# The high digit's mask of a pick: from a mask matmul and a maximum to a 0/1 product and a sum on VectorE

## Chip, cores and metric

One NeuronCore of one Trainium2 chip. The metric is the device time of one execution in microseconds (us); lower is better. Kernel before: 9692.38 us, median of 3 runs (9691.24 to 9697.79).

## The reference, cut to what matters

```
x1  = layernorm(x + L0(x))                    # 12,500 nodes, 64 features
out = layernorm(x1 + L1(x1, edge features))

L0: h = x @ W_lin + b_lin
    h = tanh(mean_over_edges(h[src]) @ W1_agg + h @ W1_root + b1)     # 16 features
    tanh(mean_over_edges(h[src]) @ W2_agg + h @ W2_root + b2)
```

There are 400,000 edges (`src`, `dst`), sorted by `dst`. Each half of L0 needs, for every edge, the 16 features of node `src`, added up by `dst`. These two passes over all edges are the phases that the change touches. L1, a third pass with a gate for each edge, isn't touched.

## The kernel before, in words

**Blocks.** The edges are cut into 125 blocks of 128 partitions x 25 slots. `pick_phase` (L494 on) runs once for each half of L0, tiles `e1` and `e2`, 125 blocks each, 250 in all. In each block 15 slots are gathered by GpSimd (POOL), one indirect DMA for each slot (L556, 15 a block). The other 10 slots (`SEL`) are *picked* on chip.

**A pick.** A node's number is split into three digits: a partition (0 to 127), a low digit (0 to 3, `HI2`) and a high digit (0 to 24, `HI1`). The table of all nodes lies in SBUF as `split_sb`, each value in two parts. For each of the ten slots:
- ScalarE makes one-hots of partition and low digit, `low_hot` (L577 four times, then L581).
- TensorE multiplies them with the table: 4 low digits x 2 parts = 8 matmuls of 400 columns into one PSUM bank (L611). The bank then holds, for each edge, 25 candidates x 16 features, one candidate for each high digit.
- VectorE has made one-hots of the high digit by column, `hi_hot` (L656, from `hi_in`, a row of digits that a DMA spreads over the partitions). A ninth matmul (L614) adds -2^126 to the 24 wrong candidates.
- VectorE reduces the bank over the 25 candidates with a maximum (`take`, L663), reading straight from PSUM.

The slots go in four groups of 3, 2, 3 and 2 (`SIZE`), groups 0 and 2 in PSUM banks 0 to 2, groups 1 and 3 in banks 3 and 4. `pick_taken` frees the banks of a group for the group after next.

**Adding up.** The ten picked rows are split into three bf16 parts (`parts`, L669 to L675: `msgs_made`). VectorE makes one-hots of `dst` within a window of 128 nodes (`make_hot`, L683, half 0 of 13 slots, half 1 of 12) and TensorE adds 25 matmuls (L629). A visit of one window ends with VectorE's addition to `acc` (L709). Most blocks need one visit, the later ones two, a few three.

**Order of the engines.** All orders are written out by hand; n is the block.
- TensorE: group 0 of block n+1; the visits of block n; groups 1, 2 and 3 of block n+1.
- VectorE: `make_hot(0)` for block n; take group 3 of n; its `hi_hot`; `parts`; for each visit `make_hot(1)`, `make_hot(0)` for the next window, the addition; then takes 0, 1 and 2 of block n+1, each followed by the `hi_hot` of a group of block n+2.
- POOL: waits for `block_used`, then the 15 gathers. Four message buffers let it run ahead.
- SyncE: for block n+2 a row `key_in` and a row `hi_in` (L525, L527), then the indices.

The setup (L253 to L475) makes the digits on VectorE (L426 to L446), turns both on TensorE (L371, 20 transposes), copies them (L344) and stores them to `sel_dram`.

Of the kernel before, what the change touches and what calls it, by code (L numbers as in the profile page):

```python
# [71 lines left out]
BIG = 2.0 ** 126  # L72
assert HI1 * HI2 >= NW and PICK <= 512

def gnn_kernel(nc, x, xw, src, dst, edge, W_linT, b_lin, W1_agg, W1_root, b1, W2_parts, W2_diag, WnT, bn, We1T, be1,
               We2T, be2, WcT, bc, WpT, bp, out):
    ctx = ExitStack()
    with ctx:
# [13 lines left out]
        sel_dram = nc.dram_tensor("sel_dram", (NB, 2 * SEL * P), F16).ap()  # L92
# [74 lines left out]
        hi_key = sb("hi_key", [P, 1])  # L167
        others = sb("others", [P, HI1, H], F32R)
        others_f = hot[0][:, :, :].rearrange("p j w -> p (j w)")[:, 0:PICK].rearrange("p (a f) -> p a f", f=H)
# [62 lines left out]
        def table_rows(dve, v, a, b, made):  # L232
# [19 lines left out]
        sel_digit = [hot[d][:, :, :].rearrange("p j w -> p (j w)")[:, 0:SB].rearrange("p (j n) -> p j n", n=NB)  # L252
                     for d in range(2)]  # L253
# [4 lines left out]
        sel_row = tiles.enter_context(nc.sbuf_tensor("sel_row", [NB, 2 * SEL * P], F16))  # L258
        sel_q = tiles.enter_context(nc.sbuf_tensor("sel_q", [P, SEL, NB], F32))
        sel_a_i = tiles.enter_context(nc.sbuf_tensor("sel_a_i", [P, SEL, NB], I32))  # L260
# [5 lines left out]
        with nc.Block() as block:  # L266
# [18 lines left out]
            @block.gpsimd  # L285
            def _(pool):
                pool.memset(ident[:, :], 0.0)
                pool.memset(upto[:, :], 1.0)
                pool.memset(ones_row[:, :], 1.0)
                pool.memset(ones_blk[:, :], 1.0)  # L290
                pool.memset(ones_all[:, :], 1.0)
                pool.memset(we1_2[:, :], 0.0)
                pool.memset(we2_2[:, :], 0.0)
                pool.memset(wn_2[:, :], 0.0)
                pool.iota(node_off_i[:, :], pattern=[[-P, HI2]], base=0, channel_multiplier=-1)
                pool.iota(iota_i[:, :], pattern=[[1, WIN]], base=0, channel_multiplier=0)
# [11 lines left out]
                pool.memset(others_f, -BIG)  # L308
                pool.drain()
                pool.affine_select(out=others_f, in_=others_f, compare_op=ALU.is_ge, fill=0.0,  # L310
                                   base=HI1 - 1, pattern=[[0, HI1], [0, H]], channel_multiplier=-1)
                pool.drain()
# [4 lines left out]
                pool.affine_select(out=add_parts[:, H:H + 1], in_=add_parts[:, H:H + 1], compare_op=ALU.not_equal,  # L317
                                   fill=1.0, base=-ONES, pattern=[[0, 1]], channel_multiplier=1)
                pool.drain()
                pool.affine_select(out=others_f, in_=others_f, compare_op=ALU.not_equal,  # L320
                                   fill=0.0, base=0, pattern=[[-1, HI1], [0, H]],
                                   channel_multiplier=1).then_inc(consts, 1)
                pool.drain()
                pool.wait_ge(a_psum, 7)
                pool.memset(acc[:, :], 0.0)

            @block.scalar
            def _(act):
# [13 lines left out]
                for k in range(0, 2 * SEL, 4):  # L342
                    w = min(4, 2 * SEL - k) * P
                    last = act.copy(sel_row[:, k * P:k * P + w], bank[k // 4][0:NB, 0:w])  # L344
# [3 lines left out]
            def _(pe):  # L348
# [21 lines left out]
                for k in range(2 * SEL):  # L370
                    last = pe.transpose(bank[k // 4][0:NB, (k % 4) * P:(k % 4 + 1) * P],  # L371
                                        sel_digit[k // SEL][:, k % SEL, :], ident[:, :])
# [18 lines left out]
            def _(dve):  # L391
# [4 lines left out]
                dve.tensor_scalar(hi_key[:, :], node_off_i[:, 0:1], -1.0, None, ALU.mult)  # L396
# [7 lines left out]
                dve.tensor_copy(others[:, :, :], others_f)  # L404
                dve.tensor_scalar(split_sb[:, NQ:, :].rearrange("p a c -> p (a c)"), others_f[:, 0:4, :]
                                  .rearrange("p a f -> p (a f)"), 0.0, None, ALU.mult)
# [26 lines left out]
                dve.tensor_copy(sel_digit[0], sel_p_i.rearrange("p (n j) -> p j n", j=SEL))  # L433
                dve.drain()
                dve.scalar_tensor_tensor(sel_q[:, :, :], sel_digit[0], -float(NQ), sel_q[:, :, :], ALU.mult, ALU.add)
# [5 lines left out]
                dve.tensor_copy(sel_digit[1], sel_a_i[:, :, :])  # L441
                dve.drain()
                dve.scalar_tensor_tensor(sel_q[:, :, :], sel_digit[1], -float(HI2), sel_q[:, :, :], ALU.mult, ALU.add)
                dve.drain()
                dve.scalar_tensor_tensor(sel_digit[0], sel_q[:, :, :], float(P), sel_digit[0], ALU.mult, ALU.add)
# [41 lines left out]
        def pick_phase(tag, table, buf, hots, tiles):  # L487
# [6 lines left out]
            hi_in = [tiles.enter_context(nc.sbuf_tensor(f"{tag}_hi_in{u}", [P, SEL * P], F16)) for u in range(2)]  # L494
            hi_hot = [tiles.enter_context(nc.sbuf_tensor(f"{tag}_hi_hot{gr}", [P, SIZE[gr] * P], F32R)) for gr in range(NGR)]
# [10 lines left out]
            hi_made = sem(f"{tag}_hi_made")  # L506
# [14 lines left out]
            with nc.Block() as block:  # L521
                @block.sync
                def _(sp):
                    def keys(n, u):
                        sp.dma_start(key_in[u][:, :], sel_dram[bass.ds(n, 1), 0:SEL * P].to_broadcast([P, SEL * P])  # L525
                                     ).then_inc(keys_in[u], 16)
                        sp.dma_start(hi_in[u][:, :], sel_dram[bass.ds(n, 1), SEL * P:].to_broadcast([P, SEL * P])  # L527
                                     ).then_inc(keys_in[u], 16)

                    def body(n, g, u):  # L530
                        if inside(n + 2):
                            sp.wait_ge(low_made, NGR * n + NGR)
                            sp.wait_ge(hi_made, NGR * n + NGR)
# [34 lines left out]
                def _(act):  # L568
                    def low_hots(gr, n, turn, u):
                        es = slice(AT[gr] * P, (AT[gr] + SIZE[gr]) * P)  # L570
                        off = key_off[:, :, 0:SIZE[gr] * P]
                        if gr == 0:
                            act.wait_ge(keys_in[u], 32 * turn)
# [23 lines left out]
                def _(pe):  # L597
# [4 lines left out]
                    def pick(gr, n):  # L602
                        pe.wait_ge(low_made, NGR * n + gr + 1)
                        pe.wait_ge(hi_made, NGR * n + gr + 1)
                        pe.wait_ge(pick_taken, NGR * n + gr + 1)
                        for k in range(SIZE[gr]):
                            e = slice(k * P, (k + 1) * P)
                            o = bank[BANK0[gr] + k][:, 0:PICK]
                            for h in range(HI2):
                                for part in range(2):  # L610
                                    pe.matmul(o, low_hot[gr][:, h, e],  # L611
                                              split_sb[:, h:HI1 * HI2:HI2, part * H:(part + 1) * H],
                                              start=(h == 0 and part == 0), stop=False)
                            last = pe.matmul(o, hi_hot[gr][:, e], others[:, :, :], start=False, stop=True)  # L614
# [36 lines left out]
                def _(dve):  # L651
                    def high_hots(gr, turn, u):
                        es = slice(AT[gr] * P, (AT[gr] + SIZE[gr]) * P)
                        if gr == 0:
                            dve.wait_ge(keys_in[u], 32 * turn)
                        dve.tensor_scalar(hi_hot[gr][:, :], hi_in[u][:, es], hi_key[:, :], None,  # L656
                                          ALU.is_equal).then_inc(hi_made, 1)

                    def take(gr, n):
                        dve.wait_ge(pick_psum, NGR * n + gr + 1)  # L660
                        found = banks[:, BANK0[gr] * 512:(BANK0[gr] + SIZE[gr]) * 512].rearrange(
                            "p (s c) -> p s c", c=512)[:, :, 0:PICK].rearrange("p s (a f) -> p s f a", f=H)
                        dve.tensor_reduce(picked[:, AT[gr]:AT[gr] + SIZE[gr], :], found, AX.X,  # L663
                                          ALU.max).then_inc(pick_taken, 1)
# [24 lines left out]
                    def body(n, g, u):  # L689
                        since, to, first = windows(dve, n, True)  # L690
                        make_hot(0, n, 0, since + 1)
                        take(3, n)
                        if inside(n + 1):
                            high_hots(3, turn_of(g, u + 1), (u + 1) % 2)
# [27 lines left out]
                    for gr in range(NGR):  # L722
                        high_hots(gr, 1, 0)
                    for gr in range(3):
                        take(gr, 0)
                        high_hots(gr, 1, 1)
# [734 lines left out]
```

## Time and profile before

| what | value |
|---|---|
| median of 3 runs | 9692.38 us |
| profiled execution | 9696.15 us |
| its span, first to last instruction | 9693.3 us |
| TensorE clock granted, mean | 0.890 of full |
| busy: TensorE, VectorE, ScalarE, POOL | 78%, 60%, 52%, 70% |

The profiled execution is 3.8 us above the median, 0.04%, and its span lies 2.9 us under its own time. PE is TensorE's matmuls and PEld its weight loads, which overlap them; DVE is VectorE, ACT ScalarE, SP SyncE. "[0.57 <-PE banks L629]" behind a row says that the engine was idle for 0.57 us before it and that PE's line 629 ended this. "issue" means that nothing which the profile shows was waited for.

### The profile page before, as it was taken

To read this page: it belongs to the slowest core of one execution; us is meant where nothing else is said; L and a number is where in the kernel's file an instruction comes from. 1 tells how busy PE (TensorE), PEld (TensorE's weight loads), DVE (VectorE), ACT (ScalarE), POOL (GpSimd) and SP (SyncE) were. 2 spreads that over 40 slices of the span, in tenths; PEclk is the share of its full clock that TensorE was granted. 3 is DMA by queue.
4 is the path that set the end of the run, shared out by engine and by line. 5 is a ranking of instruction groups with operands and counts; after the bars stand their busy time and mean duration, and the time that the engine had idled before them with its cause. 6 is when DMAs were issued, how large, how long until landed. Compare 5 with 4: busy or idle time off the path is not lost. (4 is left out here: it accounts for less than half of the span.)

```text
span 9693.3 us, 151724 instructions
## 1 busy us (share of the span) xinstructions
PE 7603.3 (78%) x46748; PEld 6946.7 (72%) x46749; DVE 5772.5 (60%) x6867; ACT 5078.8 (52%) x8646; POOL 6807.1 (70%) x6956
## 2 busy tenths in 40 slices
PE   6999999888889999998988755555555555666676
PEld 6999999888889999998888644444444444555554
DVE  4666677777756666666667544444444444555555
ACT  3666666555546666665555344444444444444443
POOL 4777777766637777777666377777777777777774
PEclk9999999999979999999999777777777777888887
DMA  3121221111112122221111022222222222222221
GB/s 76 47 48 49 49 49 46 42 39 38 38 32 49 49 49 48 46 49 40 38 38 38 31 53 50 53 49 53 49 53 49 53 49 53 49 53 49 53 49 35
DMA packets 391376, 455.55 MB, mean 47 GB/s; under 512 B 196464, under 2 KB 258631, under 8 KB 390804
## 3 DMA queue, kind: packets, MB, share of 16 engines
q0 software_dynamic: 220000, 164.28, 10.0%
q1 hardware_dynamic: 169378, 290.04, 9.6%
q10 hardware_dynamic: 1938, 0.49, 0.0%
q8 instruction: 31, 0.51, 0.0%
q14 instruction: 29, 0.24, 0.0%
HBM read 444.03 MB, written 10.27 MB: 47 GB/s over the span
## 5 line engine op out<-in xcount | busy, mean ns | idle before, releaser
L611 PE MATMUL banks<-split_sb,e_low_hot 128*128 128x400 f32 x20000 | 4286.6, 358 | 39.5 <-ACT e_low_hot L581 39.5
L611 PEld LDWEIGHTS banks<-split_sb,e_low_hot 128*128 128x128 f32 x20000 | 3799.3, 192 | 84.3 <-ACT e_low_hot L581 40.0
L817 POOL DMA_INDIRECT big<-hn_table,src_i x3125 | 3098.5, 992 | 954.0 <-issue 950.5
L556 POOL DMA_INDIRECT big<-p_table,src_i x1875 | 1808.2, 964 | 750.2 <-issue 557.9
L556 POOL DMA_INDIRECT big<-h_table,src_i x1875 | 1809.5, 965 | 732.0 <-issue 555.7
L581 ACT ACTIVATE e_low_hot<-e_key_off 128x1536 fp32r<-128x1536 f16 x1000 | 1272.1, 1272 | 1857.9 <-PE banks L614 1826.8
L577 ACT ACTIVATE e_key_off<-e_key_in,node_off 128x384 f16<-128x384 f16 (+1 forms) x4000 | 1920.9, 551 | 114.0 <-DMA e_hi_in<-sel_dram 32.3
L683 DVE SCALAR_TENSOR_TENSOR hot<-dst_f,win_base,banks 128x1536 bf16<-128x1536 f32 (+1 forms) x934 | 1762.5, 1895 | 308.6 <-issue 186.5
L663 DVE TENSOR_REDUCE picked<-banks 128x48 f32<-128x1200 f32 x1000 | 1194.2, 1194 | 1208.8 <-PE banks L614 1206.0
L851 PE MATMUL banks<-e_wide,we 128*128 128x512 f32 x1000 | 615.6, 728 | 1122.1 <-DVE e_wide L956 1072.9
L914 ACT COPY e_wide<-banks 128x512 f32<-128x512 f32 x500 | 240.7, 507 | 2071.3 <-PE banks L835 2071.3
L972 DVE SCALAR_TENSOR_TENSOR hot<-dst_f,win_base,banks 128x1664 f32<-128x1664 f32 (+1 forms) x467 | 875.4, 1897 | 708.8 <-PE banks L873 657.6
L851 PEld LDWEIGHTS banks<-e_wide,we 128*128 128x128 f32 x1000 | 216.9, 257 | 1218.3 <-issue 1184.9
L873 PEld LDWEIGHTS banks<-hot,big 128*64 128x64 f32 x8550 | 932.3, 137 | 214.8 <-issue 189.1
L873 PE MATMUL banks<-hot,big 128*64 128x128 f32 x8550 | 972.7, 274 | 128.4 <-issue 73.2
L858 PE MATMUL banks<-we,e_wide 128*128 128x128 f32 x3250 | 594.5, 359 | 420.4 <-DVE e_wide L949 420.3
L984 DVE SCALAR_TENSOR_TENSOR big<-e_wide,big 128x1600 f32<-128x1600 f32 x125 | 228.2, 1826 | 1107.5 <-DMA big<-hn_table,src_i 1105.6
L858 PEld LDWEIGHTS banks<-we,e_wide 128*128 128x128 f32 x3250 | 552.0, 264 | 464.7 <-DVE e_wide L949 462.4
L614 PE MATMUL banks<-others,e_hi_hot 128*128 128x400 f32 x2500 | 866.5, 347 | 0.0
L629 PE MATMUL banks<-hot,big 128*64 128x128 bf16 x8550 | 601.9, 226 | 243.0 <-DVE acc L709 153.2
L629 PEld LDWEIGHTS banks<-hot,big 128*64 128x64 bf16 x8550 | 516.3, 114 | 354.6 <-DVE hot L683 268.3
L908 ACT ACTIVATE e_wide<-e_wide 128x512 f32<-128x512 f32 x1000 | 549.5, 549 | 68.1
(191 smaller groups left out, 4695.5 us busy)
## 6 DMA issues: line engine op xcount, KB each, us to landing
e_wide<-in_edge SPq DMA_DIRECT2D x125, 800.0 KB, 4.6
e_key_in<-sel_dram SPq DMA_DIRECT2D x250, 320.0 KB
e_hi_in<-sel_dram SPq DMA_DIRECT2D x250, 320.0 KB
big<-hn_table,src_i POOLq DMA_INDIRECT x3125, 2.5
big<-p_table,src_i POOLq DMA_INDIRECT x1875
big<-h_table,src_i POOLq DMA_INDIRECT x1875
src_i<-in_src SPq DMA_DIRECT2D x375, 12.5 KB, 1.7
x<-in_x SPq DMA_DIRECT2D x1, 3136.0 KB, 11.2
```

The costliest lines, as they stand in the source:

```text
L556: pool.indirect_dma_start(buf[u][:, j, 0:ROW0], None, table, bass.IndirectOffsetOnAxis(ap=src_i[u][:, j:j + 1], axis=0),).then_inc(gathere ...
L577: act.activation(off[:, h, :], key_in[u][:, es], ACT.Abs, bias=node_off[:, h:h + 1])
L581: act.activation(low_hot[gr][:, :, :], off, ACT.Relu, bias=1.0, scale=-1.0).then_inc(low_made, 1)
L611: pe.matmul(o, low_hot[gr][:, h, e], split_sb[:, h:HI1 * HI2:HI2, part * H:(part + 1) * H], start=(h == 0 and part == 0), stop=False)
L614: last = pe.matmul(o, hi_hot[gr][:, e], others[:, :, :], start=False, stop=True)
L629: last = pe.matmul(sums[0:ROW0, 0:WIN], buf[u][:, j, :], hots[h][:, j - a, :], start=(j == 0), stop=(j == SLOTS - 1))
L663: dve.tensor_reduce(picked[:, AT[gr]:AT[gr] + SIZE[gr], :], found, AX.X, ALU.max).then_inc(pick_taken, 1)
L683: dve.scalar_tensor_tensor(hots[h], d.unsqueeze(2).to_broadcast([P, b - a, WIN]), win_base[:, bass.ds(window, 1)], iota_ps.unsqueeze(1).to ...
L817: pool.indirect_dma_start(buf[u][:, j, 0:F], None, table, bass.IndirectOffsetOnAxis(ap=src_i[u][:, j:j + 1], axis=0),).then_inc(gathered[u ...
L858: last = pe.matmul(pZ[q][:, (k - a) * P:(k - a + 1) * P], s1[:, k * P:(k + 1) * P], we2_2[:, :], start=True, stop=True)
L873: last = pe.matmul(sums[0:F, 0:WIN], buf[u][:, j, 0:F], hots[h][:, j - a, :], start=(j == 0), stop=(j == SLOTS - 1))
L972: dve.scalar_tensor_tensor(hots[h], d.unsqueeze(2).to_broadcast([P, b - a, WIN]), win_base[:, bass.ds(window, 1)], iota_ps.unsqueeze(1).to ...
```

## The change

The ninth matmul, `others`, `hi_hot`, `hi_in` and `hi_key` go. The high digits stay where they are made, by edge on the partitions, in `sel_hi`. Once a block VectorE makes `high`, a 0/1 value for each of the 10 slots x 25 digits. `take` multiplies the PSUM banks by it into an SBUF tile `masked` (the product frees the banks), drains, and reduces `masked` over the 25 candidates with a sum. In the reduction the candidate is the innermost index, 16 elements (64 bytes) apart, as it was in PSUM before.

```diff
-            hi_in = [... f"{tag}_hi_in{u}", [P, SEL * P], F16)) for u in range(2)]
-            hi_hot = [... f"{tag}_hi_hot{gr}", [P, SIZE[gr] * P], F32R)) for gr in range(NGR)]
+            high = [... f"{tag}_high{u}", [P, SEL, HI1], F32)) for u in range(2)]
+            masked = [... f"{tag}_masked{u}", [P, max(SIZE), PICK], F32)) for u in range(2)]
...
-                        sp.dma_start(key_in[u][:, :], sel_dram[bass.ds(n, 1), 0:SEL * P].to_broadcast([P, SEL * P])
-                                     ).then_inc(keys_in[u], 16)
-                        sp.dma_start(hi_in[u][:, :], sel_dram[bass.ds(n, 1), SEL * P:].to_broadcast([P, SEL * P])
+                        sp.dma_start(key_in[u][:, :], sel_dram[bass.ds(n, 1), :].to_broadcast([P, SEL * P])
                                      ).then_inc(keys_in[u], 16)
...
                         pe.wait_ge(low_made, NGR * n + gr + 1)
-                        pe.wait_ge(hi_made, NGR * n + gr + 1)
                         pe.wait_ge(pick_taken, NGR * n + gr + 1)
...
-                            last = pe.matmul(o, hi_hot[gr][:, e], others[:, :, :], start=False, stop=True)
...
-                    def high_hots(gr, turn, u):
-                        es = slice(AT[gr] * P, (AT[gr] + SIZE[gr]) * P)
-                        if gr == 0:
-                            dve.wait_ge(keys_in[u], 32 * turn)
-                        dve.tensor_scalar(hi_hot[gr][:, :], hi_in[u][:, es], hi_key[:, :], None,
-                                          ALU.is_equal).then_inc(hi_made, 1)
+                    def high_hots(n, u):
+                        dve.tensor_tensor(high[u % 2][:, :, :],
+                                          sel_hi[:, bass.ds(n, 1), :].rearrange("p o j -> p (o j)").unsqueeze(2)
+                                          .to_broadcast([P, SEL, HI1]),
+                                          iota_row[:, 0:HI1].unsqueeze(1).to_broadcast([P, SEL, HI1]), ALU.is_equal)
+                        dve.drain()
...
-                        found = ... .rearrange("p s (a f) -> p s f a", f=H)
-                        dve.tensor_reduce(picked[:, AT[gr]:AT[gr] + SIZE[gr], :], found, AX.X,
-                                          ALU.max).then_inc(pick_taken, 1)
+                        found = ... .rearrange("p s (a f) -> p s a f", f=H)
+                        mine = high[u % 2][:, AT[gr]:AT[gr] + SIZE[gr], :].unsqueeze(3).to_broadcast(
+                            [P, SIZE[gr], HI1, H])
+                        dve.tensor_tensor(m.rearrange("p s (a f) -> p s a f", f=H), found, mine,
+                                          ALU.mult).then_inc(pick_taken, 1)
+                        dve.drain()
+                        dve.tensor_reduce(picked[:, AT[gr]:AT[gr] + SIZE[gr], :],
+                                          m.rearrange("p s (a f) -> p s f a", f=H), AX.X, ALU.add)
...
                         if inside(n + 1):
+                            high_hots(n + 1, u + 1)
                             for gr in range(3):
-                                take(gr, n + 1)
-                                if inside(n + 2):
-                                    high_hots(gr, turn_of(g, u + 2), u % 2)
+                                take(gr, n + 1, u + 1)
```

In the setup the tile of -2^126 (POOL, L308 to L322) and its copy (L404) go, ten of the twenty transposes and two of the five copies at L344 go, and `sel_dram` halves. The high digit is written in the order `p n j`, so that the instructions which touch it there step over 10 elements (40 bytes).

## Rows read from the trace of the kernel before

**Rows 1.** The page: busy time by engine over the span

```profile
PE 7603.3 (78%) x46748; PEld 6946.7 (72%) x46749; DVE 5772.5 (60%) x6867; ACT 5078.8 (52%) x8646; POOL 6807.1 (70%) x6956
```

**Rows 2.** Busy time by stretch: length, five engines, clock, DMA share, GB/s

```profile
500.00:750.00 250.00, 249.47 (x1540) 242.44 (x1539) 173.87 (x216) 169.31 (x265) 189.85 (x198) 1.00 0.21 50
...
2250.00:2500.00 250.00, 223.18 (x1469) 214.21 (x1468) 176.00 (x198) 130.82 (x205) 151.14 (x157) 0.95 0.17 39
```

**Rows 3.** Who waited for whom: POOL from 300 to 1500 us

```profile
POOL big L556 <- issue: 286.7, 941, 0.3
POOL big L556 <- DVEq L710: 1.8, 6, 0.3
```

**Rows 4.** Groups of instructions over the span

```profile
L614 PE MATMUL banks<-others,e_hi_hot 128*128 128x400 f32 x2500 | 866.5, 347 | 0.0
L709 DVE TENSOR_TENSOR acc<-acc,banks 64x128 f32 x342 | 93.3, 273 | 0.0
```

**Rows 5.** PE in order of time: one pick, a two-visit block, a slowed pick

```profile
1508.36 1.68 PE L611 MATMUL banks<-split_sb,e_low_hot 128*128 128x400 f32 x8
1509.87 0.34 PE L614 MATMUL banks<-others,e_hi_hot 128*128 128x400 f32 x1
1510.05 1.67 PE L611 MATMUL banks<-split_sb,e_low_hot 128*128 128x400 f32 x8
...
2226.88 1.58 PE L629 MATMUL banks<-hot,big 128*64 128x128 bf16 x25
2230.22 0.91 PE L629 MATMUL banks<-hot,big 128*64 128x128 bf16 x13 [1.76 <-DVE acc L709]
2231.86 0.86 PE L629 MATMUL banks<-hot,big 128*64 128x128 bf16 x12 [0.73 <-DVE hot L683]
2232.65 1.78 PE L611 MATMUL banks<-split_sb,e_low_hot 128*128 128x400 f32 x8
...
2207.56 3.04 PE L611 MATMUL banks<-split_sb,e_low_hot 128*128 128x400 f32 x8
```

**Rows 6.** VectorE in order of time: one block with one visit

```profile
1506.46 1.39 DVE L663 TENSOR_REDUCE picked<-banks 128x48 f32<-128x1200 f32 x1
...
1508.55 0.99 DVE L663 TENSOR_REDUCE picked<-banks 128x32 f32<-128x800 f32 x1 [0.37 <-PE banks L614]
1509.46 0.35 DVE L656 TENSOR_SCALAR e_hi_hot<-e_hi_in,hi_key 128x256 fp32r<-128x256 f16 x1
1513.65 1.41 DVE L663 TENSOR_REDUCE picked<-banks 128x48 f32<-128x1200 f32 x1 [3.85 <-PE banks L614]
1514.98 0.52 DVE L656 TENSOR_SCALAR e_hi_hot<-e_hi_in,hi_key 128x384 fp32r<-128x384 f16 x1
1516.44 1.95 DVE L683 SCALAR_TENSOR_TENSOR hot<-dst_f,win_base,banks 128x1664 bf16<-128x1664 f32 x1 [0.94 <-issue]
1518.30 0.98 DVE L663 TENSOR_REDUCE picked<-banks 128x32 f32<-128x800 f32 x1
...
1519.64 0.24 DVE L669 CAST big<-picked 128x160 bf16<-128x160 f32 x1
...
1521.13 1.81 DVE L683 SCALAR_TENSOR_TENSOR hot<-dst_f,win_base,banks 128x1536 bf16<-128x1536 f32 x1
1523.39 1.95 DVE L683 SCALAR_TENSOR_TENSOR hot<-dst_f,win_base,banks 128x1664 bf16<-128x1664 f32 x1 [0.45 <-PE banks L629]
...
1525.45 1.39 DVE L663 TENSOR_REDUCE picked<-banks 128x48 f32<-128x1200 f32 x1
```

**Rows 7.** VectorE's groups, shapes kept apart

```profile
L663 DVE TENSOR_REDUCE picked<-banks 128x48 f32<-128x1200 f32 x500 | 700.7, 1401 | 978.6 <-PE banks L614 975.9
...
L1073 DVE TENSOR_TENSOR mean<-banks,inv_deg 128x480 f32<-128x480 f32 x3 | 2.0, 657 | 0.2
...
L431 DVE CAST sel_q<-big 128x1250 f32<-128x1250 int32 x1 | 1.3, 1264 | 0.0
...
L441 DVE CAST hot<-sel_a_i 128x1250 f32<-128x1250 int32 x1 | 0.8, 814 | 0.1
```

More of the change, by code:

```diff
@@ L251, in gnn_kernel @@
         sel_p_i = big[:, 1, 0:SB].bitcast(I32)
-        sel_digit = [hot[d][:, :, :].rearrange("p j w -> p (j w)")[:, 0:SB].rearrange("p (j n) -> p j n", n=NB)
-                     for d in range(2)]
+        sel_a_i = sel_p_i.rearrange("p (j n) -> p j n", n=NB)
+        sel_low = hot[0][:, :, :].rearrange("p j w -> p (j w)")[:, 0:SB].rearrange("p (j n) -> p j n", n=NB)
+        sel_high = sel_hi[:, :, :].rearrange("p n j -> p j n")
         assert SB <= SLOTS * F
@@ L307, in _ @@
                 pool.wait_ge(iotas, 2)
[L308 to L312, printed above, removed]
                 for part in (HI, MID, LO):
@@ L317, in _ @@
                 pool.affine_select(out=add_parts[:, H:H + 1], in_=add_parts[:, H:H + 1], compare_op=ALU.not_equal,
[L318 to L322, printed above, removed]
+                                   fill=1.0, base=-ONES, pattern=[[0, 1]], channel_multiplier=1).then_inc(consts, 1)
                 pool.drain()
@@ L341, in _ @@
                 act.wait_ge(sel_turned, 1)
-                for k in range(0, 2 * SEL, 4):
-                    w = min(4, 2 * SEL - k) * P
+                for k in range(0, SEL, 4):
+                    w = min(4, SEL - k) * P
                     last = act.copy(sel_row[:, k * P:k * P + w], bank[k // 4][0:NB, 0:w])
@@ L369, in _ @@
                 pe.wait_ge(sel_digits, 1)
-                for k in range(2 * SEL):
-                    last = pe.transpose(bank[k // 4][0:NB, (k % 4) * P:(k % 4 + 1) * P],
-                                        sel_digit[k // SEL][:, k % SEL, :], ident[:, :])
+                for k in range(SEL):
+                    last = pe.transpose(bank[k // 4][0:NB, (k % 4) * P:(k % 4 + 1) * P], sel_low[:, k, :], ident[:, :])
                 last.then_inc(sel_turned, 1)
@@ L432, in _ @@
                 dve.drain()
[L433 removed]
+                dve.tensor_copy(sel_low, sel_p_i.rearrange("p (n j) -> p j n", j=SEL))
                 dve.drain()
[L435 removed]
+                dve.scalar_tensor_tensor(sel_q[:, :, :], sel_low, -float(NQ), sel_q[:, :, :], ALU.mult, ALU.add)
                 dve.drain()
@@ L493, in pick_phase @@
             key_off = tiles.enter_context(nc.sbuf_tensor(f"{tag}_key_off", [P, HI2, max(SIZE) * P], F16))
-            hi_in = [tiles.enter_context(nc.sbuf_tensor(f"{tag}_hi_in{u}", [P, SEL * P], F16)) for u in range(2)]
-            hi_hot = [tiles.enter_context(nc.sbuf_tensor(f"{tag}_hi_hot{gr}", [P, SIZE[gr] * P], F32R)) for gr in range(NGR)]
+            high = [tiles.enter_context(nc.sbuf_tensor(f"{tag}_high{u}", [P, SEL, HI1], F32)) for u in range(2)]
+            masked = [tiles.enter_context(nc.sbuf_tensor(f"{tag}_masked{u}", [P, max(SIZE), PICK], F32)) for u in range(2)]
             key_in = [tiles.enter_context(nc.sbuf_tensor(f"{tag}_key_in{u}", [P, SEL * P], F16)) for u in range(2)]
@@ L610, in pick @@
                                 for part in range(2):
-                                    pe.matmul(o, low_hot[gr][:, h, e],
-                                              split_sb[:, h:HI1 * HI2:HI2, part * H:(part + 1) * H],
-                                              start=(h == 0 and part == 0), stop=False)
-                            last = pe.matmul(o, hi_hot[gr][:, e], others[:, :, :], start=False, stop=True)
+                                    last = pe.matmul(o, low_hot[gr][:, h, e],
+                                                     split_sb[:, h:HI1 * HI2:HI2, part * H:(part + 1) * H],
+                                                     start=(h == 0 and part == 0), stop=(h == HI2 - 1 and part == 1))
                         last.then_inc(pick_psum, 1)
@@ L691, in body @@
                         make_hot(0, n, 0, since + 1)
-                        take(3, n)
-                        if inside(n + 1):
-                            high_hots(3, turn_of(g, u + 1), (u + 1) % 2)
+                        take(3, n, u)
                         parts(u)
@@ L721, in _ @@
                     dve.sem_inc(pick_taken, 2)
-                    for gr in range(NGR):
-                        high_hots(gr, 1, 0)
+                    high_hots(0, 0)
                     for gr in range(3):
-                        take(gr, 0)
-                        high_hots(gr, 1, 1)
+                        take(gr, 0, 0)
                     with dve.Fori(0, turns) as g:
```

33 lines of the change are left out of this document (13 added, 20 removed).

## The prediction

> **What bounds the kernel now.** The page's busy shares come first [rows 1]: no engine is over 78%, so no share names a bound; it has to be read by stage. The table of stretches does that [rows 2]. In the pick phases there are two kinds of stretch. In the first, blocks with one visit, POOL issues 198 gathers in 250 us; at 15 a block that is 18.94 us a block. In the second, blocks with two visits, it issues 157: 23.9 us a block. PE is busy for 249 of 250 us in the first, which looks like the bound, but the list of waits says otherwise [rows 3]: over 1200 us POOL waited for "issue" alone, 0.3 us before each gather, and for VectorE's release of a buffer for 1.8 us. An engine that never waits for another sets the pace, so **POOL bounds the one-visit blocks**. PE is close behind: a pick takes 1.69 us, start to start [rows 5], ten take 16.9, the add-up 1.6, together 18.5 and some tenths of changeovers. In two-visit blocks PE and VectorE bound each other: PE's add-up runs from 2226.88 to 2232.65, 5.77 us, with waits of 1.76 us (the addition) and 0.73 us (the second window's one-hots) inside [rows 5]; 5.77 and 16.9 and 0.3 of changeovers are 23.0. The other 0.9 us of the 23.9 is the clock: it was granted at 0.95 there and 1.00 in the first stretch [rows 2], which is time at the lower of the two levels (1.2 instead of 2.4 GHz), and eight matmuls took 3.04 us instead of 1.68 in such a spell [rows 5]. The engine had been idle for the two waits just before.
>
> There are 342 additions to `acc` in 250 blocks [rows 4], so 92 visits beyond the first: I count 158 blocks of one visit and 92 of two.
>
> **What goes on PE.** 2500 matmuls, one of nine in each pick [rows 4]. Pick time falls to 8/9 of 1.69, 1.50 us, so 1.9 us a block. In one-visit blocks that buys nothing: POOL still needs 18.94. In two-visit blocks it is worth up to 1.9 us, if VectorE keeps up. That is the question.
>
> **VectorE's work in a block.** I take the one-visit block from 1506.46 to 1525.45 [rows 6], 18.99 us. Its idle times are 0.37, 3.85, 0.94 and 0.45, so 13.38 us is work, start to start. The four takes with the one-hots behind them, which go, are 1.72 (1506.46 to 1508.55, less 0.37), 1.26 (1508.55 to the end at 1509.81), 1.85 (1513.65 to 1515.50) and 1.34 (1518.30 to 1519.64): 6.17 us.
>
> In come, for each group, a product, a drain and a sum:
> - The product. The nearest row has the same form, PSUM times a value repeated over 16 features (L1073) [rows 7]: 480 elements in 657 ns, 0.157 us and 1.04 ns an element. So 1200 elements take 1.41 us and 800 take 0.99.
> - The sum. The present maximum takes 1401 ns for 1200 elements at a step of 64 bytes, also 1.04 ns each (L663) [rows 7], but from PSUM. No row shows a sum at such a step in SBUF. The nearest is L431: 1250 elements read from SBUF at a step of 40 bytes took 1264 ns where the contiguous L441 took 814 [rows 7]. L441 moves two elements at a time: 625 steps at 1.04 ns and 0.163 us. With the same fixed part L431 took 1.76 ns a step. **Bounds**: 1.04 ns an element from below (a sum writes one value for 25 read, and PSUM's step was free), 2.48 from above (the excess of 0.72 doubled, if two streams side by side hid half of it). I take 1.76, since L431 reads the same memory in the same manner: 2.27 us for 1200, 1.56 for 800.
> - A drain costs some 0.08 us after an instruction, and without one the next starts 0.08 early [rows 6]; they cancel within a take. A wide take is 3.68 us and a narrow one 2.55, all four 12.46.
> - `high` once a block: 250 elements, 0.42 us, and a drain: 0.50.
>
> 12.96 in, 6.17 out: +6.79. The loads of the loop's bounds (0.94 "issue") now pass behind the last sum and cost nothing; if they do not, they add up to 0.9. **VectorE's chain is 13.38 + 6.79 = 20.2 us**, above POOL's 18.94. A further visit adds 3.8 (1.73 for half 1, 2.06 from 1523.39 to 1525.45), so 24.0.
>
> *What a page says.* The Trainium skill, "Vector Engine (DVE) Microarchitecture Reference", section 5.2, has a port at full rate only while it reads adjacent pairs of words: a source that hops on every element ran at 1.73 ns, steps of 24 words at 2.50, while one one-source stream alternating between two regions kept the full rate. L431 agrees with the first figure; by the 2.50 the total would be the upper bound's, about 10,610, by the third the fast rival's, 9,627; no row here has a step of 16 words in SBUF.
>
> **The loop through PE.** Count from the end of `parts`. PE adds half 0, waits for half 1's one-hots at 1.81, ends at 2.7, picks five slots for groups 1 and 2 by 10.2. VectorE has done one-hots, addition, `high` and takes 0 and 1 by 10.5, then needs group 2. PE is there 0.3 us earlier, so VectorE alone bounds. PE now idles 3.4 us a block (20.2 less 15.0, 1.6 and 0.2), in two pieces around the start of the add-up, more than the 2.5 us that came before the slow spells above. I charge the same 0.9 us a block less 0.3 to 0.4 of slack: 0.5.
>
> **Everything else.** `hi_in`'s DMAs (250 of 320 KB, queued by SP, which only feeds the keys) go from behind a load that nobody waited for; covered by the two-block lead, and nothing is queued behind them but the next indices. PE's wait for `hi_made` goes; `pick_taken` comes now from the product, as long as the old maximum. ScalarE's one-hots wait for PE and have slack. In the setup ten transposes, two copies and the -2^126 tile go, four instructions get a step of 40 bytes (0.45 us each as in L431 against L441, up to 1 for those of two inputs): a few us either way, 0 taken, 5 as bound.
>
> **The sum.** One visit: 20.2 + 0.5 - 18.94 = +1.76, times 158 = +278 us. Two visits: 24.0 + 0.5 - 23.9 = +0.6, times 92 = +55. The profiled execution took 9696; 9696 + 333 = **10,029**, say 10,030. It lies 4 us over the median, which I neglect. Of the 333, 125 are the clock.
>
> **Rivals.**
> 1. *The sum costs more*, up to 2.48 ns: takes 4.54 and 3.13, VectorE's chain 23.1, slack enough to swallow the clock's share. 158 x 4.1 + 92 x 2.9 = +918: 10,614. For: 64 bytes is a power of two, where 40 is not. Against: L431. Chance 22%, for 10,200 to 10,614.
> 2. *Faster: the sum reads at full rate.* Takes 2.81 and 1.98, chain 17.3. The loop through PE then decides: 10.2, take 2.81, `make_hot` and a changeover 1.96, take 1.98, `parts` 1.5, 18.5 in all, under POOL's 18.94: one-visit blocks stay as they are. With two visits PE reaches 14.0 instead of 10.2: 22.3, and 0.9 of clock, 23.2 against 23.9. 92 x 0.75 = -69: 9,627. It decides where the sum costs under about 1.3 ns an element. For: the PSUM maximum at this very step. Against: L431. Chance 25%.
> 3. *Full rate, but the clock falls in one-visit blocks too*: PE idles 2 us around each add-up. Half of 0.9 is beyond the slack: 158 x 0.4 = +63, total 9,690 to 9,760. 8%.
> 4. *The change does not do what it says*, for instance PE still paces itself by something unseen: no change, 9,696. 3%.
>
> **How the numbers follow.** The forecast, 1.76 ns or near it, has 42%, with its own range of 9,900 to 10,200. The range of all goes from 9,620 to 10,600. A measurement of this kernel can tell 0.2%, 19 us, from no change. Faster 0.25 (rival 2); same 0.07 (rival 4 and half of 3); slower 0.68.
>
> **What would show it.** The sum over 1200 elements at 2.27 us is right; 1.40 makes it rival 2, 2.7 or more rival 1. The product at 1.41. POOL's waits for L710 in the one-visit stretch should fill from 1.8 us to over 100; if they stay empty, I am wrong about the bound. Gathers in 250 us: 181 instead of 198, and 153 instead of 157. PE's granted clock under 1.00 in one-visit stretches; if it holds, 9,900 is nearer. Outside the two pick phases nothing should move.

## The result, and the profile after

The changed kernel takes 10479.85 us (median of 8 runs, 10465.01 to 10501.21) where the kernel before takes 9693.36 us (median of 8): ratio 1.0813, 95% interval 1.0801 to 1.0825. It is slower by 786 us, 8.1%. The forecast was 10,030, slower by 333. The direction was right, and the time lies within the range of all cases (9,620 to 10,600), but outside the forecast's own range (9,900 to 10,200): the size was off by a factor of 2.4. The profiled execution took 10503.66 us.

The page's busy shares, beside [rows 1]:

```profile
PE 7739.4 (74%) x44238; PEld 6999.2 (67%) x44239; DVE 7469.8 (71%) x7115; ACT 5078.7 (48%) x8644; POOL 6786.1 (65%) x6953
```

VectorE is busy for 1697 us more, PE has 2510 matmuls fewer (2500 of the mask, ten of the setup) and is yet busy for 136 us more: its matmuls got slower. A matmul of the add-up takes 286 ns on the average where it took 226, and one of a pick 373 where it took 358 (L591 here, L611 before). The add-up's group before and after:

```profile
L629 PE MATMUL banks<-hot,big 128*64 128x128 bf16 x8550 | 601.9, 226 | 243.0 <-DVE acc L709 153.2 <-DVE hot L683 73.7 <-issue 11.8
L608 PE MATMUL banks<-hot,big 128*64 128x128 bf16 x8550 | 916.7, 286 | 939.3 <-issue 722.1 <-DVE hot L669 152.3 <-DVE acc L693 64.0
```

The table of stretches, beside [rows 2], has the reason in its clock column:

```profile
500.00:750.00 250.00, 215.14 (x1194) 206.18 (x1193) 222.53 (x190) 145.99 (x230) 162.94 (x171) 0.90 0.13 26
...
2250.00:2500.00 250.00, 208.19 (x1193) 196.84 (x1192) 215.87 (x182) 118.19 (x186) 132.57 (x139) 0.82 0.10 21
```

The granted clock is 0.90 in the one-visit stretch, where it was 1.00, and 0.82 in the two-visit one, where it was 0.95. POOL makes 171 gathers in the first stretch and 139 in the second, where the forecast had 181 and 153. VectorE, at 89% busy, has become the engine with the least slack. The waits from 300 to 1500 us, beside [rows 3], say the same: POOL now waits for VectorE's release, and VectorE at times for picks.

```profile
POOL big L537 <- DVEq L694: 163.4, 48, 4.7
...
DVE e_masked L646 <- PE banks L591: 54.5, 53, 1.9
```

VectorE's groups, shapes kept apart, beside [rows 7]: the sum (L649) and the product (L646).

```profile
L649 DVE TENSOR_REDUCE picked<-e_masked 128x48 f32<-128x1200 f32 x500 | 1144.7, 2289 | 45.8
...
L649 DVE TENSOR_REDUCE picked<-e_masked 128x32 f32<-128x800 f32 x500 | 781.6, 1563 | 45.7
...
L646 DVE TENSOR_TENSOR e_masked<-banks,e_high 128x1200 f32<-128x1200 f32 x500 | 703.7, 1407 | 391.8 <-PE banks L591 350.7 <-issue 39.4
...
L646 DVE TENSOR_TENSOR e_masked<-banks,e_high 128x800 f32<-128x800 f32 x500 | 492.5, 985 | 25.8 <-PE banks L591 22.6
```

The sum takes 2289 and 1563 ns, forecast 2.27 and 1.56; the product 1407 and 985, forecast 1.41 and 0.99. So the times of the new instructions were right. One block in order of time, beside [rows 6]:

```profile
1512.95 1.41 DVE L646 TENSOR_TENSOR e_masked<-banks,e_high 128x1200 f32<-128x1200 f32 x1 [0.16 <-issue]
1514.45 2.32 DVE L649 TENSOR_REDUCE picked<-e_masked 128x48 f32<-128x1200 f32 x1
1516.67 1.00 DVE L646 TENSOR_TENSOR e_masked<-banks,e_high 128x800 f32<-128x800 f32 x1
...
1519.41 1.41 DVE L646 TENSOR_TENSOR e_masked<-banks,e_high 128x1200 f32<-128x1200 f32 x1
...
1523.27 1.95 DVE L669 SCALAR_TENSOR_TENSOR hot<-dst_f,win_base,banks 128x1664 bf16<-128x1664 f32 x1
...
1533.91 1.41 DVE L646 TENSOR_TENSOR e_masked<-banks,e_high 128x1200 f32<-128x1200 f32 x1 [0.16 <-issue]
...
1541.51 1.41 DVE L646 TENSOR_TENSOR e_masked<-banks,e_high 128x1200 f32<-128x1200 f32 x1 [1.20 <-PE banks L591]
```

From 1512.95 to 1533.91 VectorE never waits for PE: 20.96 us. I call this its bare chain, the length of a block by VectorE's own instructions and drains alone. In the next block it waits 1.20 us ahead of the take of group 2. PE's rows of the same blocks:

```profile
1511.57 15.35 PE L591 MATMUL banks<-split_sb,e_low_hot 128*128 128x400 f32 x80
1529.86 0.91 PE L608 MATMUL banks<-hot,big 128*64 128x128 bf16 x13 [2.95 <-issue]
1531.42 1.01 PE L608 MATMUL banks<-hot,big 128*64 128x128 bf16 x12 [0.66 <-DVE hot L669]
1532.36 16.65 PE L591 MATMUL banks<-split_sb,e_low_hot 128*128 128x400 f32 x80
```

PE idles for 2.95 and 0.66 us around the add-up, and the 80 matmuls behind it take 16.65 us instead of 15.35: part of them ran at the lower clock level. The two L608 rows are the halves of the add-up.

**Blocks.** In all tables below a block is counted in the trace from the start of the last instruction of `parts` to the next such start, and grouped by the additions to `acc` in between. Over both pick phases there are 158 with one visit, 90 with two and none with three; the last block of each phase, also of two visits, has no next start. That is the prediction's count of 158 and 92, and the "few three" of the kernel's description don't occur. Means: 18.9 and 23.9 us before, 22.1 and 27.1 after. 158 x 3.24 and 90 x 3.25 are 804 us. The third phase starts 804.9 us later (first gather of L798 at 6344.17, of L817 at 5539.24 before), and the two spans differ by 808.6 us, so the whole difference lies in the pick phases, to within 4 us.

### The profile page after: what moved, and what is told of

It is laid out like the page before. It is cut to its first block and busy times, and to the rows that moved or that the text cites. A ratio compares the mean times of both kernels' runs of the same rounds, so it can differ in the third digit from the quotient of the medians.

```text
span 10501.9 us, 147354 instructions
## 1 busy us (share of the span) xinstructions
PE 7739.4 (74%) x44238; PEld 6999.2 (67%) x44239; DVE 7469.8 (71%) x7115; ACT 5078.7 (48%) x8644; POOL 6786.1 (65%) x6953
## 5 line engine op out<-in xcount | busy, mean ns | idle before, releaser
L591 PE MATMUL banks<-split_sb,e_low_hot 128*128 128x400 f32 x20000 | 4161.2, 373 | 37.5 <-ACT e_low_hot L562 37.5
L591 PEld LDWEIGHTS banks<-split_sb,e_low_hot 128*128 128x128 f32 x20000 | 4048.0, 205 | 104.8 <-issue 42.4
L798 POOL DMA_INDIRECT big<-hn_table,src_i x3125 | 3101.2, 992 | 954.0 <-issue 951.4
L649 DVE TENSOR_REDUCE picked<-e_masked 128x48 f32<-128x1200 f32 x1000 | 1926.4, 1926 | 91.4
L669 DVE SCALAR_TENSOR_TENSOR hot<-dst_f,win_base,banks 128x1536 bf16<-128x1536 f32 (+1 forms) x934 | 1749.1, 1896 | 113.5 <-issue 58.0
L608 PE MATMUL banks<-hot,big 128*64 128x128 bf16 x8550 | 916.7, 286 | 939.3 <-issue 722.1
L608 PEld LDWEIGHTS banks<-hot,big 128*64 128x64 bf16 x8550 | 768.6, 152 | 1115.9 <-issue 808.9
L646 DVE TENSOR_TENSOR e_masked<-banks,e_high 128x1200 f32<-128x1200 f32 x1000 | 1196.2, 1196 | 417.5 <-PE banks L591 373.3
L839 PE MATMUL banks<-we,e_wide 128*128 128x128 f32 x3250 | 623.9, 372 | 419.0 <-DVE e_wide L930 418.5
L839 PEld LDWEIGHTS banks<-we,e_wide 128*128 128x128 f32 x3250 | 578.9, 275 | 463.5 <-DVE e_wide L930 460.6
```

The costliest lines, as they stand in the source:

```text
L591: last = pe.matmul(o, low_hot[gr][:, h, e], split_sb[:, h:HI1 * HI2:HI2, part * H:(part + 1) * H], start=(h == 0 and part == 0), stop=(h = ...
L608: last = pe.matmul(sums[0:ROW0, 0:WIN], buf[u][:, j, :], hots[h][:, j - a, :], start=(j == 0), stop=(j == SLOTS - 1))
L646: dve.tensor_tensor(m.rearrange("p s (a f) -> p s a f", f=H), found, mine, ALU.mult).then_inc(pick_taken, 1)
L649: dve.tensor_reduce(picked[:, AT[gr]:AT[gr] + SIZE[gr], :], m.rearrange("p s (a f) -> p s f a", f=H), AX.X, ALU.add)
L669: dve.scalar_tensor_tensor(hots[h], d.unsqueeze(2).to_broadcast([P, b - a, WIN]), win_base[:, bass.ds(window, 1)], iota_ps.unsqueeze(1).to ...
L798: pool.indirect_dma_start(buf[u][:, j, 0:F], None, table, bass.IndirectOffsetOnAxis(ap=src_i[u][:, j:j + 1], axis=0),).then_inc(gathered[u ...
```

## The experiments

Ahead of each experiment two explanations were written down, Theory A and Theory B, with what each would measure. The kernel before ran beside every experiment; its medians there are 9690 to 9698 us, and ratios are to the one beside. Of e5, e6 and e8 there is a single run each.

| kernel | time, us | one visit, us | two visits, us | clock, 500 to 1500 us | clock, 2000 to 2400 us |
|---|---|---|---|---|---|
| before | 9693 | 18.9 | 23.9 | 1.00 | 0.95 |
| changed | 10480 | 22.1 | 27.1 | 0.89 | 0.82 |
| e1_feature_major | 10208 | 20.9 | 25.8 | 0.93 | 0.84 |
| e2_filled_pe | 10146 | 20.8 | 25.4 | 1.00 | 0.95 |
| e3_no_mask_matmul | 9544 | 18.9 | 22.3 | 0.97 | 0.96 |
| e4_hots_ahead | 9696 | 19.2 | 23.3 | 1.00 | 0.94 |
| e5_feature_major_filled | 9996 | 20.3 | 24.7 | 1.00 | 0.97 |
| e6_step_24_words | 11479 | 26.4 | 30.4 | 0.83 | 0.82 |
| e7_loads_hidden | 9597 | 18.8 | 22.9 | 1.00 | 0.94 |
| e8_order_alone | 10063 | 20.7 | 24.8 | 0.95 | 0.89 |

### e3_no_mask_matmul: PE's part alone

On the kernel before; it leaves the masking out, so that its output isn't the reference's.

```diff
-                            last = pe.matmul(o, hi_hot[gr][:, e], others[:, :, :], start=False, stop=True)
...
+                                                     start=(h == 0 and part == 0), stop=(h == HI2 - 1 and part == 1))
```

> The kernel before, without the ninth matmul of each pick (L614), and with VectorE's work untouched: the wrong candidates aren't masked, so the maximum is over all 25. It shows what PE's part of the change is worth alone. Theory A (POOL bounds the one-visit blocks at 18.94 us): these stay at 18.9, the two-visit blocks go from 23.9 to 22.0 to 22.6, total 9,520 to 9,620. Theory B (PE bounds both): 1.7 us less in every block, total 9,270 to 9,320.

Measured: 9543.71 us, ratio 0.9849 (0.9833 to 0.9865). One-visit blocks stay at 18.9 us, two-visit ones go from 23.9 to 22.3. From 300 to 1500 us POOL's waits are still nearly all its own:

```profile
POOL big L556 <- issue: 280.7, 921, 0.3
...
POOL big L556 <- DVEq L709: 7.9, 26, 0.3
...
PE banks L628 <- DMA big<-p_table,src_i: 93.7, 61, 2.2
```

Theory A holds, and the last line shows it most directly: with its work shortened, PE waits for the gathers themselves, 1.3 us in each one-visit block. POOL bounds these blocks, and all that the removed matmul can give is 146 us. PE was no less full before (idle for 0.06 us in a one-visit block), so its own rows could not have decided between the two. PE's work here fell by 1.7 us a block in 158 blocks for nothing.

### e2_filled_pe: the clock's share

```diff
+                    def fill():
+                        flat = split_sb[:, :, :].rearrange("p a c -> p (a c)")
+                        for _ in range(14):
+                            pe.matmul(bank[5][:, 0:PICK], flat[:, 0:P], split_sb[:, 0:HI1 * HI2:HI2, 0:H],
+                                      start=True, stop=True)
...
                             pick(0, n + 1)
+                        fill()
                         add_up(n, g, u)
```

> The changed kernel, with 14 matmuls of 400 columns into PSUM bank 5, which nobody reads, between the pick of group 0 and the add-up, where PE idles some 2.9 us a block. It only adds work to PE. Theory A (PE's idle time lowers the clock, the slowed picks then make VectorE wait some 1.4 us a block at L646): the granted clock goes from 0.90 and 0.82 in the pick stretches to 0.97 or more, VectorE's waits for picks go under 100 us in all, blocks at 21.0 and 25.2 us, total 10,050 to 10,200. Theory B (the clock costs nothing, VectorE's own chain is all): 10,480 or slower, since the fill delays the add-up.

Measured: 10146.01 us, ratio 1.0471 (1.0454 to 1.0489), 334 us less than the changed kernel, for 3500 matmuls *more* on PE (14 in each of 250 blocks). The stretches, and PE in one block:

```profile
500.00:1500.00 1000.00, 957.96 (x5708) 911.62 (x5706) 947.15 (x817) 613.71 (x960) 701.29 (x729) 1.00 0.13 28
2000.00:2400.00 400.00, 356.45 (x2266) 337.69 (x2264) 369.87 (x315) 204.55 (x320) 227.76 (x238) 0.95 0.11 23
```

```profile
1203.51 2.79 PE L599 MATMUL banks<-split_sb 128*128 128x400 f32 x14
1206.38 0.91 PE L614 MATMUL banks<-hot,big 128*64 128x128 bf16 x13
1207.94 0.86 PE L614 MATMUL banks<-hot,big 128*64 128x128 bf16 x12 [0.66 <-DVE hot L676]
1208.73 15.54 PE L591 MATMUL banks<-split_sb,e_low_hot 128*128 128x400 f32 x80
```

The fill takes the place of the idle time and the clock is at 1.00 in one-visit stretches; in two-visit ones it comes to 0.95 only, under the 0.97 that Theory A wanted. VectorE's waits for picks over the span, in the changed kernel and here:

```profile
DVE e_masked L646 <- PE banks L591: 373.3, 315, 15.9
DVE e_masked L653 <- PE banks L591: 92.2, 69, 14.7
```

Theory A holds in the rest: of the 786 us some 334 came with the lower clock. What is left in a one-visit block, 20.8 us, is VectorE's chain: it waits for no pick there. In a two-visit one it still waits 0.67 us for picks, and the chain is 24.7.

### e1_feature_major: the step

```diff
-                            "p (s c) -> p s c", c=512)[:, :, 0:PICK].rearrange("p s (a f) -> p s a f", f=H)
-                        mine = high[u % 2][:, AT[gr]:AT[gr] + SIZE[gr], :].unsqueeze(3).to_broadcast(
-                            [P, SIZE[gr], HI1, H])
+                            "p (s c) -> p s c", c=512)[:, :, 0:PICK].rearrange("p s (a f) -> p s f a", f=H)
+                        mine = high[u % 2][:, AT[gr]:AT[gr] + SIZE[gr], :].unsqueeze(2).to_broadcast(
+                            [P, SIZE[gr], H, HI1])
...
-                        dve.tensor_tensor(m.rearrange("p s (a f) -> p s a f", f=H), found, mine,
+                        dve.tensor_tensor(m.rearrange("p s (f a) -> p s f a", f=H), found, mine,
...
-                                          m.rearrange("p s (a f) -> p s f a", f=H), AX.X, ALU.add)
+                                          m.rearrange("p s (f a) -> p s f a", f=H), AX.X, ALU.add)
```

> The changed kernel with one thing different: the product reads PSUM and writes its SBUF tile with the candidate innermost, so the sum over 25 candidates reads adjacent words. Same instructions, same elements. Theory A (the 64-byte step in SBUF is what the sum pays for, and PSUM's step is free): product still 1.41 and 0.99 us, sum 1.40 and 0.99 instead of 2.29 and 1.56, VectorE's chain in a one-visit block 18.0 instead of 21.0 us; blocks then at 19.0 to 19.6 and 22.5 to 23.5 us (the clock may still fall), total 9,640 to 9,800. Theory B (the cost is the added instructions, whatever their order in memory): product or sum stays as slow as before, total above 10,300.

Measured: 10207.72 us, ratio 1.0546 (1.0526 to 1.0565). The instructions' times came out as Theory A had them, the total did not. The groups from 300 to 1500 us:

```profile
L646 DVE TENSOR_TENSOR e_masked<-banks,e_high 128x1200 f32<-128x1200 f32 x114 | 160.5, 1407 | 115.2 <-PE banks L591 105.9 <-issue 9.2
L649 DVE TENSOR_REDUCE picked<-e_masked 128x48 f32<-128x1200 f32 x114 | 159.9, 1403 | 10.4
L649 DVE TENSOR_REDUCE picked<-e_masked 128x32 f32<-128x800 f32 x115 | 113.4, 986 | 10.5
```

The product now reads PSUM over 64 bytes and costs the same 1407 ns; the sum reads adjacent words and costs 1403 and 986. So it is the step in SBUF, and only there, that was paid for. Yet the block fell from 22.1 only to 20.9 us. VectorE in order of time:

```profile
1204.22 1.40 DVE L649 TENSOR_REDUCE picked<-e_masked 128x48 f32<-128x1200 f32 x1
1206.65 0.99 DVE L646 TENSOR_TENSOR e_masked<-banks,e_high 128x800 f32<-128x800 f32 x1 [1.03 <-PE banks L591]
...
1211.21 1.41 DVE L646 TENSOR_TENSOR e_masked<-banks,e_high 128x1200 f32<-128x1200 f32 x1 [2.49 <-PE banks L591]
1212.70 1.40 DVE L649 TENSOR_REDUCE picked<-e_masked 128x48 f32<-128x1200 f32 x1
1215.06 1.95 DVE L669 SCALAR_TENSOR_TENSOR hot<-dst_f,win_base,banks 128x1664 bf16<-128x1664 f32 x1 [0.95 <-issue]
```

VectorE has time now, and spends it waiting: 1.03 and 2.49 us for picks, 0.95 for the loads of the loop's bounds. The loop of the prediction (picks of groups 1 and 2, take 2, one-hots, take 3, `parts`, add-up) decides, and it is longer than the 18.5 us that I gave it. So the total is neither theory's: over A's 9,800 and under B's 10,300.

### e5_feature_major_filled: how long that loop is

e1_feature_major with `fill` of 10 matmuls.

> e1_feature_major with 10 idle-filling matmuls into PSUM bank 5 before the add-up. Theory A (a loop through PE bounds e1, and the clock lengthens it): granted clock 0.98 or more in the one-visit stretches, blocks 20.0 to 20.5 instead of 20.9 us, two-visit ones 24.3 to 25, total 9,980 to 10,100. Theory B (e1's 20.9 us are all clock): blocks at 19.0 us, total about 9,700.

Measured: 9996.39 us (one run, beside 9697.88 for the kernel before), clock 1.00, one-visit blocks 20.3 us. Theory A: 0.56 us of e1's 20.9 are the clock and the loop itself is 20.3 us at full clock. A part of that could be the fill's, since it stands in PE's queue ahead of the add-up; no run separates the two.

### e4_hots_ahead: cut the loop

```diff
+                    def next_takes(n, u):
+                        ahead = dve.value_load(visits[0:1, bass.ds(n, 1)], min_val=0, max_val=NB * NW - 1)
+                        take(0, n, u)
+                        take(1, n, u)
+                        make_hot(0, n, 0, ahead + 1)
+                        take(2, n, u)
...
                         since, to, first = windows(dve, n, True)
-                        make_hot(0, n, 0, since + 1)
                         take(3, n, u)
```

> e1_feature_major with one thing moved: VectorE makes the first one-hots of a block (half 0, L669 by the line of the changed kernel) before the take of group 2, where e1 had it wait 2.5 us for PE, and not after it. Theory A (in e1 a loop bounds the block: picks of groups 1 and 2, take 2, a gap for the loads of the loop's bounds, one-hots, take 3, parts, add-up; 3 us of it go): VectorE's work is 18.0 us and PE's 17 to 18, so one-visit blocks fall from 20.9 us to POOL's 18.9 to 19.2, two-visit ones from 25.9 to 22.2 to 23.2; PE idles less and the clock rises above e1's 0.93 and 0.85; total 9,550 to 9,680, at or under the kernel before. Theory B (VectorE's chain, or its drains, bound e1 too): total stays over 10,000.

Measured: 9696.1 us, ratio 0.9998 (0.9989 to 1.0007), no difference from the kernel before. One-visit blocks 19.2 us, two-visit 23.3: nearly Theory A, 0.1 us above its two-visit blocks and 16 us above its total. The move of one instruction of 1.95 us into VectorE's idle time is worth 512 us beside e1, the clock that comes back with it included (0.93 to 1.00 in one-visit stretches). What holds it now stands in VectorE's own rows:

```profile
1204.44 0.40 DVE L633 TENSOR_TENSOR e_high<-sel_hi,iota_row 128x250 f32<-128x250 f32 x1
1205.72 1.41 DVE L646 TENSOR_TENSOR e_masked<-banks,e_high 128x1200 f32<-128x1200 f32 x1 [0.87 <-issue]
...
1216.02 0.99 DVE L646 TENSOR_TENSOR e_masked<-banks,e_high 128x800 f32<-128x800 f32 x1 [0.75 <-issue]
...
1223.54 0.40 DVE L633 TENSOR_TENSOR e_high<-sel_hi,iota_row 128x250 f32<-128x250 f32 x1
```

19.10 us from one `high` to the next without a wait for PE, 1.62 of them at loads. So VectorE now bounds the one-visit blocks, by 0.3 us. POOL doesn't show it as a wait, because its four buffers let it run ahead: it makes 792 gathers in 1000 us, 18.94 us a block.

### e7_loads_hidden: and its gaps

```diff
-                        ahead = dve.value_load(visits[0:1, bass.ds(n, 1)], min_val=0, max_val=NB * NW - 1)
                         take(0, n, u)
-                        take(1, n, u)
+                        ahead = take(1, n, u, lambda: dve.value_load(
+                            visits[0:1, bass.ds(n, 1)], min_val=0, max_val=NB * NW - 1))
...
-                        since, to, first = windows(dve, n, True)
-                        take(3, n, u)
+                        since, to, first = take(3, n, u, lambda: windows(dve, n, True))
```

`take` calls the function behind its product and ahead of its drain.

> e4_hots_ahead with the loads of the loop's bounds put behind the product of a take and ahead of its drain, so that they pass while the product runs; in e4 VectorE stood still for 0.87 and 0.75 us a block at them. Theory A (two-visit blocks of e4 are bound by VectorE's own chain of 22.8 us, of which 1.6 are these gaps; one-visit ones by POOL): one-visit blocks unchanged at 18.9 us, two-visit ones from 23.3 to 21.5 to 22.5, total 9,560 to 9,640, faster than the kernel before. Theory B (the two-visit blocks of e4 are bound by PE's waits and the clock): no change, 9,690.

Measured: 9596.7 us, ratio 0.9901 (0.9884 to 0.9917): 94 us, 1.0%, under the kernel before (four runs of 9590 to 9601 beside seven of 9683 to 9696) and 883 under the changed one. The blocks are at 18.8 and 22.9 us, so Theory A's total holds, but the two-visit blocks miss its 21.5 to 22.5, and two thirds of the gain (0.39 us in 158 blocks, 0.33 in 90) came in the one-visit ones, where it had expected none. There VectorE had been the bound in e4; now it is POOL: PE waits 0.9 us a block for the gathers. One gap only moved: behind the product of take 3 the three loads outlast it.

```profile
1208.25 0.98 DVE L646 TENSOR_TENSOR e_masked<-banks,e_high 128x800 f32<-128x800 f32 x1
1210.39 0.99 DVE L650 TENSOR_REDUCE picked<-e_masked 128x32 f32<-128x800 f32 x1 [1.16 <-issue]
```

### e8_order_alone: the same order with the old layout

The changed kernel with the diffs of e4 and e7.

> The changed kernel with the order of e7 (one-hots ahead of take 2, loads hidden), and with its own layout, so that the sum still steps over 64 bytes. Theory A (VectorE's chain of 21 us bounds, and the clock's share of 1.2 us came in through the wait ahead of take 2): one-visit blocks at 20.7 to 21.3 us, two-visit ones at 24.8 to 25.5, total 10,100 to 10,250, with the clock still at 0.90 or so and VectorE's waits for picks under 100 us. Theory B (order is all that was wrong with the changed kernel): under 9,800.

Measured: 10062.94 us (one run, beside 9690.8), blocks 20.7 and 24.8 us.

```profile
DVE e_masked L646 <- PE banks L591: 39.0, 27, 15.6
```

Theory A, with a total 37 us under its range and the clock at 0.95 and 0.89, higher than its "0.90 or so". Part of what the order gives back is thus the clock's rise. The clock that is still missing costs little: in a one-visit block VectorE waits 0.02 us for picks, where the changed kernel had it wait 1.05. Between e8 and e7 lies the step alone, 466 us.

### e6_step_24_words: is it the step's size?

```diff
-            masked = [... [P, max(SIZE), PICK], F32)) for u in range(2)]
+            masked = [... [P, max(SIZE), HI1, 24], F32)) for u in range(1)]
...
-                        m = masked[gr % 2][:, 0:SIZE[gr], :]
+                        m = masked[0][:, 0:SIZE[gr], :, 0:H]
...
+                        dve.drain()
```

> The changed kernel with rows of 24 words instead of 16 in its SBUF tile, so that the sum steps over 96 bytes instead of 64; to make room there is one tile instead of two, with a drain behind each sum. Theory A (the price depends on the step, and 24 words cost 2.5 ns an element as the Trainium skill's Vector Engine (DVE) Microarchitecture Reference, section 5.2, has it for two-input instructions): sum over 1200 elements 3.1 us, over 800 2.1, blocks about 3.5 to 4 us longer, total near 11,400. Theory B (any step beyond adjacent words costs the same 1.78 ns): sums stay at 2.29 and 1.56, only the drains add 0.3 to 0.6 us a block, total 10,550 to 10,650.

Measured: 11478.57 us (one run, beside 9697.88).

```profile
L649 DVE TENSOR_REDUCE picked<-e_masked 128x48 f32<-128x1200 f32 x500 | 1518.8, 3038 | 45.8
L649 DVE TENSOR_REDUCE picked<-e_masked 128x32 f32<-128x800 f32 x500 | 1037.7, 2075 | 45.5
```

From the two sizes, (3038 - 2075) / 400 = 2.41 ns an element at 96 bytes; by the same sum 1.82 at 64 bytes and 1.04 for adjacent words (e1: 1403, 986). Theory A: the price depends on the step. The Trainium skill's "Vector Engine (DVE) Microarchitecture Reference", section 5.2, gives 2.50 ns for a step of 24 words on two-input instructions; this one-input sum, at 2.41, nearly agrees. Of the 4.3 us that a one-visit block takes over the changed kernel's, the sums make only 2.5 (0.75 and 0.51, twice each). The drain behind each sum brings 2.4 more, since the loads of the bounds no longer pass behind the last one: VectorE's "issue" ahead of L670 is 2.5 us a one-visit block, where it was 0.1 ahead of L669. Against that its waits for picks, 1.05 us, are gone. One such gap:

```profile
1209.22 3.04 DVE L649 TENSOR_REDUCE picked<-e_masked 128x48 f32<-128x1200 f32 x1
1215.10 1.95 DVE L670 SCALAR_TENSOR_TENSOR hot<-dst_f,win_base,banks 128x1664 bf16<-128x1664 f32 x1 [2.84 <-issue]
```

## Why the prediction was right, and where it was wrong

**POOL bounds the one-visit blocks; the matmul buys nothing there: right.** e3 shows it: 18.9 us with and without it, and PE waits for gathers when it is gone. The argument, that POOL never waits for another engine, was weaker than the result: PE hardly waited either.

**The prices of the product and of the sum: right**, within 1%. The step in SBUF was the risk that the prediction named, the nearest row (L431) gave 1.76 ns an element where 1.82 was measured, and e1 shows that it is the step: its sum differs in nothing but the order in which it reads. That the loads hide behind the last sum was right too: no gap at 1523.27, and 2.84 us of it in e6, where a drain forbids it.

**VectorE's chain, 20.2 us: too small by 0.6 to 0.8.** The term that failed is "a drain costs some 0.08 us after an instruction, and without one the next starts 0.08 early; they cancel within a take". They don't: from take 1 to take 2 it is 2.74 us (1516.67 to 1519.41), where I had 2.55, and from take 2 to the one-hots 3.86 (1519.41 to 1523.27), where I had 3.68. Over the four takes of this block that is 0.55 us, and `high` is 0.07 more. `parts` adds 0.25 here, but 0.05 on the average. e2 gives the mean chain: 20.8 us with one visit, and 24.7 with two, where I had 24.0. 158 x 0.65 and 90 x 0.7 are some 165 us of the missing 453.

**The clock, 0.5 us a block: too small by more than half.** The step that failed is "I charge the same 0.9 us a block less 0.3 to 0.4 of slack". PE's idle time was near what I had foreseen, 3.2 us in a one-visit block where I had 3.4. The price was taken from blocks with 2.4 us of it, and did not carry over: the clock was at the lower level, half the upper one, for 36% of the time in two-visit blocks (0.82) where it had been for 10% (0.95), and for 22% in one-visit ones (0.89) where it had never been. e2, with nothing changed but PE's idle time, gives the price: 22.1 against 20.8 us and 27.1 against 25.4, 1.3 and 1.8 us a block, 334 in all where I had 125. That is 209 of the missing 453. In the two-visit blocks of e2 the clock is not whole, so this is a lower bound, and their 0.67 us of waits for picks, 60 us in all, are in neither of my two terms. The three together, 165, 209 and 60, are 434. e8 shows what the price hangs on: its clock is under full too, but its one-hots stand ahead of take 2, and VectorE hardly waits for a pick.

**The range held by luck.** 10,480 lies where only rival 1 had a chance (10,200 to 10,614), and the mechanism of rival 1 is not what happened: the sum costs 1.82 ns an element and not 2.48.

**Rival 2, faster at full rate: wrong, even on its own condition.** e1 meets the condition and is slower by 5.5%. Its loop through PE had 18.5 us; at full clock it is 20.3 (e5). I had given the changeover between take 2 and the one-hots 0.1 us and it takes 1.0 to 1.4 when the sum is short: the loads of the bounds start behind the drain ahead of the sum, and outlast it. That is about half of the 1.8 us; how the rest divides no run shows. **Rival 3** named the clock in one-visit blocks, at 0.4 us, where it is 1.3 in the changed kernel and 0.56 in e1.

**What stays open**: what the clock of 0.94 costs in e7's two-visit blocks (of their 22.9 us VectorE waits 0.39 for picks, so at most that goes through these waits, and 22.5 are its chain); what the fill itself costs in e2 and e5; and what the step costs a sum for other sizes than 4, 64 and 96 bytes.

## What to carry to other kernels

Where work moves from an engine with a full queue to one with room, price the loop of waits between them and not only the engines' sums: here more than half of the loss (417 of 786 us, e8) came back with the same instructions, and one load more, in another order. Before a TensorE instruction is removed, ask whether PE is the bound in that stretch; if not, the time saved turns into idle time, and idle time can turn into a lower clock (1.00 to 0.97 in e3, where it cost nothing; 0.89 in the changed kernel, where VectorE then waited for picks). In a product followed by a reduction, let the pass that reads PSUM do the transposition, so that the reduction reads SBUF in order.

## What was not expected of the hardware

- 3500 matmuls whose result nobody reads made the kernel 334 us faster, by holding the granted clock at 1.00 instead of 0.89 in one-visit stretches.
- A step of 64 bytes costs VectorE nothing in PSUM (the product over 1200 elements takes 1407 ns with adjacent words in the changed kernel and with this step in e1) and 0.78 ns an element in SBUF; one of 96 bytes costs 1.37.
- Loads of loop bounds behind a drain cost 2.5 us of VectorE's time a block in e6, and 0.1 in the one-visit blocks of the changed kernel, where a sum of 2.3 us without a drain behind it hides them.
